# Layer norm, similarity counters and a low-rank FFN: another way to the first batch's scales, and new orders on four engines

### What does this kernel compute?

```python
def _layernorm(x, axis=-1, eps=1e-5):
    m = jnp.mean(x, axis=axis, keepdims=True)
    v = jnp.var(x, axis=axis, keepdims=True)
    return (x - m) / jnp.sqrt(v + eps)
...
def attn(data, W1, b1, W2):                 # data = xn, (16, 2048, 1024)
    sq = jnp.sum(data * data, axis=-1, keepdims=True)
    normed = data * jax.lax.rsqrt(jnp.maximum(sq, 1e-12))
    sim = jnp.einsum('bnd,bmd->bnm', normed, normed)
    counter = jnp.sum(jax.nn.relu(sim), axis=-1, keepdims=True)
    counter = jax.nn.softplus(counter @ W1 + b1)
    return jnp.concatenate([data, counter], axis=-1) @ W2
def ffn(x, U1, V1, b1, U2, V2, b2):         # ranks 256, hidden 4096
    P = jnp.einsum('bsd,dr->bsr', x, U1)
    H = jax.nn.gelu(jnp.einsum('bsr,rf->bsf', P, V1) + b1)
    Q = jnp.einsum('bsf,fr->bsr', H, U2)
    return jnp.einsum('bsr,rd->bsd', Q, V2) + b2
...
xn = _layernorm(x)
x = x + attn(xn, W1, b1, W2) + ffn(xn, U1, V1, b1, U2, V2, b2)
```

### What was edited?

The root of variance plus epsilon is now taken by ScalarE in one step per tile (`deviation`), and VectorE inverts it (`inverse`) and makes the bias (`shift`), where VectorE inverted, ScalarE took the root and ScalarE made the bias. VectorE normalises tiles 2 and 5 in place of 1 and 3. A tile's statistics are issued in two halves, with other steps between. The norms' factor is multiplied by the inverse deviation in two steps (`r_part`, `r_squared`). TensorE runs 138 unread products at the start where it ran 100, and 35 more behind the transposes of tile 0; transposes run further ahead of products. The orders of VectorE, ScalarE, TensorE and GpSimd in the first batch's similarity stage are new.

```diff
@@ -21,12 +21,9 @@
 NT = 4
 LAG = 3
 ZCAP = 30.0
-SCALES = tuple((i, i + 1) for i in range(12)) + ((12, 14), (14, 16))
-ROW_AT = (3, 5, 7, 9, 10, 12)
 SPREAD_AT = (8, 9, 12, 13)
 SIM_BUFS = 12
-BY_VECTOR = (1, 3)
-WARM = 100
+BY_VECTOR = (2, 5)
 FACTORS = ((0, 4), (4, 6), (6, 8), (8, 10), (10, 12), (12, 16))
 NF = len(FACTORS)
 TURN_FROM = (16, 0)
...
+        def unread(n):
+            for _ in range(n):
+                e.matmul(qbank[0][:, 0:128], onesb[:, :], onesb[:, :], start=True, stop=True)
 
         def project(b, t, rc):
...
@@ -471,13 +462,53 @@
                 r_rows(1, t)
 
         e.wait_ge(set_done, 1)
-        for _ in range(WARM):
-            e.matmul(sbank[3][:, 0:128], onesb[:, :], onesb[:, :], start=True, stop=True)
+        unread(138)
         e.wait_ge(ident_in, 16)
         for b in range(NB):
-            sims(b)
             if b == 0:
+                transposes(0, 0)
+                unread(35)
+                transposes(0, 1)
+                transposes(0, 2)
+                sim_products(0, 0)
+                sim_products(0, 1)
+                sim_products(0, 2)
+                transposes(0, 3)
+                transposes(0, 4)
+                r_rows(0, 0)
+                sim_products(0, 3)
+                transposes(0, 5)
+                sim_products(0, 4)
+                transposes(0, 6)
+                r_rows(0, 1)
+                sim_products(0, 5)
+                transposes(0, 7)
+                sim_products(0, 6)
+                r_rows(0, 2)
+                transposes(0, 8)
+                sim_products(0, 7)
...
@@ -528,39 +560,49 @@
             m2 = mv[b][:, :].rearrange("p (i s) -> p i s", s=2)
             return m2[:, j0:j1, 0], m2[:, j0:j1, 1]
 
-        def scale_square(n):
-            j0, j1 = SCALES[n]
-            mean, var = moments(0, j0, j1)
-            e.wait_ge(bn_done[0], j1)
-            for j in range(j0, j1):
-                shifted = after(e.tensor_scalar(out=a2[:, j:j + 1], in0=var[:, j - j0:j - j0 + 1], scalar1=1e-5,
-                                                scalar2=None, op0=ADD))
-            if j0 not in BY_VECTOR:
-                for j in range(j0, j1):
-                    e.tensor_scalar(out=y2[:, j:j + 1], in0=mean[:, j - j0:j - j0 + 1], scalar1=-1.0,
-                                    scalar2=None, op0=MUL)
-            e.wait_ge(v_col, shifted)
-            e.reciprocal(columns(i2, j0, j1, 0), columns(a2, j0, j1, 0)).then_inc(inv_square, 1)
+        def half_stats(i, h):
+            if h == 0:
+                e.wait_ge(x_full[i % 12], 16 * (i // 12 + 1))
+            o = bnout[:, 12 * (i % 4):12 * (i % 4) + 12]
+            last_half[i] = after(e.bn_stats(o[:, 6 * h:6 * h + 6], slots[i % 12][:, 512 * h:512 * h + 512]))
+
+        def whole_stats(i):
+            e.wait_ge(v_col, last_half[i])
+            e.bn_aggr(mv[0][:, 2 * i:2 * i + 2], bnout[:, 12 * (i % 4):12 * (i % 4) + 12]).then_inc(bn_done[0], 1)
+
+        def inverse(i):
+            e.wait_ge(std_done, i + 1)
+            e.reciprocal(nr[0][:, i:i + 1], i2[:, i:i + 1]).then_inc(inv_done, 1)
+
+        def shift(i):
+            mean, _ = moments(0, i, i + 1)
+            e.wait_ge(inv_done, i + 1)
+            e.tensor_scalar(out=biasn[0][:, i:i + 1], in0=mean, scalar1=nr[0][:, i:i + 1], scalar2=-1.0,
+                            op0=MUL, op1=MUL).then_inc(stat_done[0], 1)
+            r_part(i)
+
+        def r_part(i):
+            _, var = moments(0, i, i + 1)
+            e.tensor_scalar(out=a2[:, 16 + i:17 + i], in0=var, scalar1=VAR_MIN, scalar2=nr[0][:, i:i + 1],
+                            op0=MAX, op1=MUL).then_inc(part_done, 1)
 
         def normalise_first(i):
-            n = next(n for n, (_, j1) in enumerate(SCALES) if i < j1)
-            e.wait_ge(inv_done, n + 1)
+            e.wait_ge(inv_done, i + 1)
             if i >= 2:
                 xntok_read(e, 0, i - 2)
-            dst = xntok[i % 2][:, :]
             mean, _ = moments(0, i, i + 1)
-            e.tensor_scalar(out=dst, in0=slots[i % 12], scalar1=mean, scalar2=nr[0][:, i:i + 1],
+            e.tensor_scalar(out=xntok[i % 2][:, :], in0=slots[i % 12], scalar1=mean, scalar2=nr[0][:, i:i + 1],
                             op0=SUB, op1=MUL).then_inc(xn_vector, 1)
+            r_part(i)
 
         def r_squared(m):
             j0, j1 = FACTORS[m]
-            _, var = moments(0, j0, j1)
-            e.wait_ge(inv_square, next(n for n, (_, k) in enumerate(SCALES) if k == j1) + 1)
+            e.wait_ge(part_done, j1)
             for j in range(j0, j1):
-                ins = e.tensor_scalar(out=a2[:, 16 + j:17 + j], in0=var[:, j - j0:j - j0 + 1], scalar1=VAR_MIN,
-                                      scalar2=i2[:, j:j + 1], op0=MAX, op1=MUL)
+                ins = e.tensor_scalar(out=y2[:, 16 + j:17 + j], in0=a2[:, 16 + j:17 + j],
+                                      scalar1=nr[0][:, j:j + 1], scalar2=None, op0=MUL)
             settle(ins)
-            e.reciprocal(columns(i2, j0, j1, 1), columns(a2, j0, j1, 1)).then_inc(r_square, 1)
+            e.reciprocal(columns(i2, j0, j1, 1), columns(y2, j0, j1, 1)).then_inc(r_square, 1)
...
         e.wait_ge(set_done, 1)
         for b in range(NB):
             if b == 0:
-                tile_stats(0)
-                scale_square(0)
-                tile_stats(1)
-                scale_square(1)
-                tile_stats(2)
-                scale_square(2)
-                normalise_first(1)
-                tile_stats(3)
-                scale_square(3)
+                half_stats(0, 0)
+                half_stats(0, 1)
+                whole_stats(0)
+                inverse(0)
+                shift(0)
+                half_stats(1, 0)
+                half_stats(1, 1)
+                whole_stats(1)
+                half_stats(2, 0)
+                half_stats(2, 1)
+                inverse(1)
+                whole_stats(2)
+                shift(1)
+                half_stats(3, 0)
+                half_stats(3, 1)
+                inverse(2)
+                whole_stats(3)
+                normalise_first(2)
+                half_stats(4, 0)
+                inverse(3)
+                half_stats(4, 1)
+                shift(3)
+                whole_stats(4)
                 r_squared(0)
-                normalise_first(3)
-                tile_stats(4)
-                scale_square(4)
-                tile_stats(5)
-                scale_square(5)
+                inverse(4)
+                half_stats(5, 0)
+                shift(4)
+                half_stats(5, 1)
+                whole_stats(5)
+                half_stats(6, 0)
+                half_stats(6, 1)
+                whole_stats(6)
+                inverse(5)
+                half_stats(7, 0)
+                normalise_first(5)
+                inverse(6)
+                sim_row(0, 0)
+                shift(6)
+                half_stats(7, 1)
                 r_squared(1)
-                tile_stats(6)
-                scale_square(6)
-                sim_row(0, 0)
+                whole_stats(7)
                 sim_row(0, 1)
+                half_stats(8, 0)
+                inverse(7)
                 sim_row(0, 2)
-                tile_stats(7)
-                scale_square(7)
+                half_stats(8, 1)
+                shift(7)
                 sim_row(0, 3)
-                tile_stats(8)
-                scale_square(8)
+                whole_stats(8)
+                half_stats(9, 0)
                 sim_row(0, 4)
+                half_stats(9, 1)
+                inverse(8)
                 r_squared(2)
+                whole_stats(9)
+                shift(8)
+                half_stats(10, 0)
                 sim_row(0, 5)
-                tile_stats(9)
-                scale_square(9)
+                inverse(9)
+                half_stats(10, 1)
+                shift(9)
+                whole_stats(10)
                 r_squared(3)
-                tile_stats(10)
-                scale_square(10)
+                half_stats(11, 0)
+                half_stats(11, 1)
+                inverse(10)
                 sim_row(0, 6)
-                tile_stats(11)
-                scale_square(11)
+                whole_stats(11)
+                shift(10)
+                half_stats(12, 0)
+                half_stats(12, 1)
+                inverse(11)
+                whole_stats(12)
+                half_stats(13, 0)
                 sim_row(0, 7)
-                tile_stats(12)
+                half_stats(13, 1)
+                whole_stats(13)
+                shift(11)
+                half_stats(14, 0)
                 r_squared(4)
                 sim_row(0, 8)
-                tile_stats(13)
-                scale_square(12)
-                tile_stats(14)
+                half_stats(14, 1)
+                whole_stats(14)
+                half_stats(15, 0)
+                inverse(12)
+                half_stats(15, 1)
```

(199 more changed lines are left out.)

### Where does the old version spend its time?

The page is one execution under the profiler, slowest core; times in us unless marked ns, Lnnn a source line. Parts: engine busy times, 40 slices in busy tenths (PEclk is TensorE's granted clock), DMA queues, the critical chain, the costliest instruction groups (busy, mean ns, idle before and its releaser), DMA issues.

```text
span 653.2 us, 10462 instructions; the slowest of 8 cores (650.3 to 653.2 us)
## 1 busy us (share of the span) xinstructions
PE 637.5 (98%) x3191; PEld 306.6 (47%) x3252; DVE 337.4 (52%) x701; ACT 361.1 (55%) x516; POOL 189.4 (29%) x170
## 2 busy tenths in 40 slices
PE   6899999999999999999999999999999999999997
PEld 6555544444444444444454544444444444444443
DVE  4896372856955683675556446262270343227031
ACT  4898736760883478077503343677087437806750
POOL 1059964001502220231109664100510250033011
PEclk8999999999999999999999999999999999999999
DMA  8959999136662854385266000000420150043002
GB/s 233 319 72 144 193 210 156 32 101 161 196 197 93 197 192 127 116 236 171 90 191 165 2 2 1 1 2 0 165 94 1 40 204 15 0 130 130 1 22 108
DMA packets 42166, 73.62 MB, mean 113 GB/s; under 512 B 19584, under 2 KB 24704, under 8 KB 42112
## 3 DMA queue, kind: packets, MB, share of 16 engines
q1 hardware_dynamic: 29280, 47.22, 25.4%
q0 software_dynamic: 12688, 25.69, 16.7%
q10 hardware_dynamic: 144, 0.03, 0.0%
HBM read 61.40 MB, written 16.78 MB: 120 GB/s over the span
## 4 chain that ended last, share of the span: by engine, by line
PE 95%; DVE 2%; issue 1%; DMA 1%; ACT 0%; DVEq 0%; SPq 0%; ACTq 0%
PE s L364 17%; PE s L447 17%; PE s L393 17%; PE q L401 17%; PE s L433 17%; PE s L440 4%; PE s L376 4%; DMA stage<-x 1%; PE tb L324 1%; DVE bnout L520 1%; PE tb L385 1%; PE q L337 0%; DVE bnout L521 0%; DVE mv L522 0%; ACT xT L795 0%
## 5 line engine op out<-in xcount | busy, mean ns | idle before, releaser
L948 ACT ACTIVATE hb<-s,fb1c 128x512 bf16<-128x512 f32 x256 | 172.1, 688 | 99.2 <-PE s L393 98.9
L393 PE MATMUL s<-pT,v1sb 128*128 128x512 bf16 x501 | 146.7, 380 | 0.6
L401 PE MATMUL q<-hb,u2sb 128*128 128x512 bf16 x501 | 146.4, 379 | 0.6
L364 PE MATMUL s<-xT 128*128 128x512 bf16 (+3 forms) x626 | 120.5, 350 | 2.2 <-DVE pT L606 1.2
L447 PE MATMUL s<-w2sb,cf 128*128 128x512 bf16 x502 | 116.4, 380 | 0.5
L433 PE MATMUL s<-w2sb,xT 128*128 128x512 bf16 x500 | 116.1, 380 | 0.6
L1045 POOL TENSOR_TENSOR stage<-stage,b2b 128x1024 f32<-128x1024 f32 x32 | 76.5, 2393 | 111.7 <-DMA stage<-x 93.9
L1054 POOL DMA_DIRECT2D out<-stage x31 | 18.7, 604 | 291.4 <-DVE stage L680 291.4
L364 PEld LDWEIGHTS s<-xT 128*128 128x128 bf16 x640 | 60.2, 99 | 58.5 <-issue 2.1
L680 DVE TENSOR_TENSOR stage<-s,stage 128x512 f32<-128x512 f32 x64 | 41.6, 687 | 88.7 <-PE s L447 88.7
L979 POOL TENSOR_TENSOR cf<-cf,scaled 128x512 f32<-128x512 f32 (+2 forms) x72 | 78.0, 1102 | 28.1 <-ACT scaled L842 27.2
(11 more groups left out here) (77 smaller groups left out, 483.5 us busy)
## 6 DMA issues: line engine op xcount, KB each, us to landing
stage<-x SPq DMA_DIRECT2D x80, 512.0 KB, 5.3
out<-stage POOLq DMA_DIRECT2D x31, 512.0 KB, 3.4
w2sb<-W POOLq DMA_DIRECT2D x8, 512.0 KB, 25.8
v1sb<-V POOLq DMA_DIRECT2D x4, 512.0 KB, 6.6
u2sb<-U POOLq DMA_DIRECT2D x4, 512.0 KB, 14.8
b2b<-b SPq DMA_DIRECT2D x1, 512.0 KB, 12.0
u1sb<-U POOLq DMA_DIRECT2D x1, 512.0 KB, 6.7
v2sb<-V POOLq DMA_DIRECT2D x1, 512.0 KB, 30.0
```

Of the source, the lines that this page charges most:

```text
L364: ins = e.matmul(sbank[bank][:, 0:w], own[:, dc * 512 + s_ * 128:dc * 512 + (s_ + 1) * 128], other[:, dc * 512:dc * 512 + w], start=(dc == ...
L393: ins = e.matmul(sbank[bank][:, :], v1sb[:, rc * 4096 + fc * 128:rc * 4096 + (fc + 1) * 128], pT[t][:, rc * 512:(rc + 1) * 512], start=(rc ...
L401: ins = e.matmul(qbank[rc][:, :], u2sb[:, fc * 256 + rc * 128:fc * 256 + (rc + 1) * 128], hbf[fc % 4][:, :], start=(fc == 0), stop=(fc == 31))
L948: e.activation(out=hbf[fc % 4][:, :], in_=sbank[bank][:, :], func=AFT.Gelu_apprx_tanh, bias=fb1c[:, fc:fc + 1]).then_inc(s_free[bank], 1)
```

### How fast was the old version?

| what | before |
|---|---|
| median of the runs | 654.46 us |
| profiled execution, its own time | 654.7 us |
| span of its slowest core | 653.2 us (all cores 650.3 to 653.2) |
| TensorE busy | 637.5 us, 98% |
| ScalarE busy | 361.1 us, 55% |
| VectorE busy | 337.4 us, 52% |
| GpSimd busy | 189.4 us, 29% |

### What was expected?

The prediction took TensorE, busy 98% of the span, to bound the kernel. It summed 654.5 - 2.0 (opening) + 0.9 (VectorE's row passes) = 653.4 us, range 651.8 to 655.0.

### What happened to the run time?

The edit hardly moved the run time (-0.35%).

| what | before | after |
|---|---|---|
| median of the runs | 654.38 us | 652.02 us |
| ratio after/before, 95% interval | | 0.9965 [0.9955, 0.9974] |
| span of the slowest core | 653.2 us | 650.7 us |
| spans of all cores | 650.3 to 653.2 us | 648.2 to 650.7 us |
| TensorE busy | 637.5 us | 642.8 us |

The kernel became faster by 0.35%, 2.3 us (0.0035 x 654.4). The forecast was 653.4, range 651.8 to 655.0. In some executions of an eight-core program a die is disturbed and the time is much longer; the ratios and the times of the experiments leave those out. The last two lines of the table are read from the timelines of all eight cores of one execution and are used throughout: the projections are what follows the similarity stage, and their start moved by 2.45 us, the whole gain.

A forecast was written before the change was run, and what follows sets the result against it.

The forecast's parts named there:

- Where the change acts: First batch's similarity stage: gain only in the opening before 26.4 us, where TensorE works 10.73 of 17.10 us.
- What the opening gains: Opening: tile 4's products ready on the ScalarE side at about 24.4 us against 26.41, 2.0 us gained.
- what everything waits for: Opening: tile 1 was taken as what everything waits for; TensorE idles 2.81 us before its transposes.
- Tile 0: Opening: tile 0 comes a few tenths of a microsecond later, as opening products outlast its normalisation, at no cost.
- The bias step: ScalarE loses its 0.29 us bias step on each of its tiles.
- TensorE's clock as one of the two costs: Opening: TensorE idles, then works at a lower clock (mean 0.80); 138 plus 35 unread products should keep it up.
- VectorE gives 0.9 us back: Similarity stage: VectorE's row passes, behind more statistics, free the four PSUM banks later; loss put at 0.9 us.
- The way to a slower kernel: Row passes behind half a tile's statistics stall TensorE 0.5 to 1 us at several tiles, 3 us in all: 655.5 us.

### Why was the prediction right within its range and wrong on one of its terms?

The kernel took 652.02 us after 654.38 before, ratio 0.9965 [0.9955, 0.9974]; the forecast was 653.4 us, within a range of 651.8 to 655.0. The gain was 2.3 us, and 1.1 had been forecast. The range held the time of the kernel before as well, so that falling inside it says little; the gain itself was put at half of what it was.

**Main cause.** In the first batch's opening, the chain of waits before ran through VectorE's list from 9.42 us on: statistics, two normalisations and small scale steps came one after another, and tile 4's statistics started only at 18.50 us. The new orders let VectorE reach them at 15.72 us, as soon as the tile's transfer has landed. Over eight cores these statistics end 2.8 us earlier, and of that 2.3 us are left when tile 4's products start. The new arithmetic, which takes the bias step off ScalarE, keeps that gain. With the old arithmetic in the new orders the statistics ended just as early (16.82 us, against 16.89), but 1.1 us were lost again before the normalisation and 1.7 us behind tile 4's products, and the kernel was slower than before (1.0022 [1.001, 1.0035]). With the new arithmetic in the old orders it took 667.84 us (1.0205), because VectorE stood 12.3 us waiting for ScalarE's roots and freed the PSUM banks late. With only ScalarE's bias step put back into the changed kernel, unused, the ratio was 0.9996 against 0.9965: that one step costs about 2.0 of the 2.3 us (by the intervals 0.6 to 3.5), of which 1.5 us show on a typical core. What the single orders are worth (VectorE's, ScalarE's, TensorE's, the choice of tiles 2 and 5 for VectorE) was not run apart and stays open.

**Where the change acts: right.** The forecast said that TensorE bounds the kernel and that the gain can only come from the opening. On the median core, tile 4's products started 2.34 us earlier and the projections behind the stage 2.45 us earlier, which is the whole gain.

**What the opening gains: right in size, not in its reason.** It was put at 2.0 us, from ScalarE's lost bias step and from the earlier handing on of four tiles; 2.34 us was measured. That VectorE's list set the opening was not in it. It took tile 1 for what everything waits for, but tile 1's transposes stayed where they were (14.31 and 14.24 us on the median core) while tile 4's products moved. Tile 0 was to come a few tenths of a microsecond later at no cost; on the slowest core it came 0.96 us later, and tile 1 was not held up by it. The bias step was counted at its row's 0.29 us. It holds ScalarE for 0.37 to 0.46 us, mostly 0.43 or 0.44, because the normalisation that needs its result starts that long after it. The Trainium skill, ScalarE: Activation LUTs, Rules for kernel authors, budgets about 0.3 us for an activation whose bias is a one-column operand, plus 0.83 ns an element. The rows agree: the new root, whose bias is such an operand, and the old bias step, whose scale is one, both take 0.28 to 0.31 us. The hand-over comes on top.

**TensorE's clock as one of the two costs: wrong for the kernel before, partly right for the changed one.** The forecast named the lower clock and TensorE's idling as what costs time. With the new unread products alone in the kernel before, the clock from 15 to 20 us rose from 0.54 to 1.00 and the time did not move (0.9994 [0.9981, 1.0008]): TensorE finished sooner and waited for the next tile. In the changed kernel, where tile 4 comes 2 us earlier, the lower clock did hold the path up on most cores. With the old number of unread products in it the ratio was 0.998 [0.997, 0.999], 1.0 us above the changed kernel, though the intervals overlap at their ends. On six of the eight cores the way from tile 4's normalisation to its products was 0.46 to 1.22 us longer than the 4.63 or 4.64 us that it takes on every core of the changed kernel. Leaving out just the 35 products behind tile 0 cost nothing (0.9955 [0.9941, 0.9968]).

**VectorE gives 0.9 us back: wrong, this is the term that missed.** The forecast took the row passes, placed behind more statistics, to hold up the four PSUM banks. The first of them ran at 23.47 us and not at 24 to 25, ahead of tile 4's products at 24.23, and TensorE was busy for 51.60 of the 51.60 us from 26.4 to 78.0. From tile 4's products to the projections the median core took 60.4 us, against 60.5 before. Nothing was given back: with 0.0 in place of 0.9 the forecast's sum is 652.5 us.

**The way to a slower kernel**, 3 us of stalls behind late row passes, did not come about for the same reason. The mechanism is real, though: with the new arithmetic in the old orders, TensorE waited 7.5 us for row passes on the slowest core.

### What carries over to other kernels?

Follow the chain of waits in the opening to the engine whose list it runs through, and ask when that engine gets to the tile that the busy engine needs. A raised clock on an engine that then waits is worth nothing, as the unread products alone showed; once the tiles came earlier, the added products were worth about 1 us, though not clearly beyond the intervals. A step of one element per partition costs its duration and the hand-over to whatever needs it: 0.29 us of duration was 0.43 us of ScalarE here, fourteen times in a stage that feeds TensorE. When arithmetic is split so that two engines pass a value to and fro, put other work between the two halves: with the steps at once behind each other the new arithmetic cost 13.4 us (0.0205 x 654.3), and spread out in the new orders it was worth 3.7 us against the old arithmetic in the same orders (0.0057 x 654.4). To compare openings of two executions, measure from one event to the next on each core, since the start itself moves with the arrival of the input.

### What did the runs show of the hardware?

- The new arithmetic and the new orders (with the unread products) are each slower alone (1.0205 and 1.0022) and faster together (0.9965).
- The granted clock was 0.50 from 15 to 20 us on the changed kernel's slowest core without its added unread products, after 3.53 us of waiting, then 0.91 and 1.00 in the next two stretches of 5 us while the products went on. The 24 products of the first three tiles took 4.58 us where they take 3.03 at full clock, and from tile 4's normalisation to its products it was 5.60 us where it is 4.64 at full clock.
- The cores of one execution differ by up to 2 us in when tile 4's products start, with the same program (22.21 to 24.23 us in the changed kernel). Their statistics of tile 4 differ by as much (15.20 to 17.22 us), and on six of the eight cores VectorE waited for a transfer of x just ahead of them. The slowest core sets the time, so a change that leaves the median core alone can still move it.
